# An LSTM and a spiking layer in one loop: chunks of 4 steps, input products in other steps, o in unit form

## The chip, the cores and the metric

The kernel runs on one core of a Trainium2 chip. The metric is device time in microseconds (us) of the whole program; a smaller number is better. Five engines take part: TensorE (PE in the rows; its weight loads are PEld), VectorE (DVE), ScalarE (ACT), GpSimd (POOL), and SyncE (SP), which issues DMAs. Each engine runs its own program in order, and engines wait for each other by counting semaphores.

## The reference

Two recurrent layers run over a sequence of 1024 steps, batch 2, width 256, each added to its input:

```
a = xW_t + h @ Wh                      # xW = x @ Wx + b, gates i, f, o, g of 256 each
c = sigmoid(f) * c + sigmoid(i) * tanh(g)
h = sigmoid(o) * tanh(c)               # layer 0; y = x + h
u = al * (u - s) + (1 - al) * (y_t @ W.T + s @ V0)   # V0: V with a zero diagonal
s = (u > 1)                            # layer 1; out = y + s
```

Everything is float32. `h` starts from `cond`, as do `u` and `s`. Step t of layer 0 needs step t-1, and so does step t of layer 1; layer 1 can run some steps behind layer 0.

## The kernel before

One program, 1024 LSTM steps in chunks of `STEPS` = 8, with the spiking layer `LAG` = 9 steps behind in the same loop. Two layouts occur. In "rows" a result is [batch and step rows x units]: the state is the stationary operand, the weights move, and VectorE turns 32x32 blocks (`STREAM_TRANSPOSE`) to bring the result to "units" (units on partitions), in which the state lives. In "unit form" the weights are stationary and the state moves, and the result needs no turn.

TensorE, per step (`pe_step`): wait for h (`h_ready`); `product` (L168, 16 pairs of weight load and matmul in the trace) for f and i in rows, `product_g` (L177, 32 pairs) for g in unit form, `product` for o in rows; once per chunk, at step 0, the product of y for the spiking layer into `wy_ps`; then `pe_rec` (L209), the recurrent product of the spikes, into `rec_ps`. At the last step of a chunk `pe_seed` (L186) follows: bias and x products for all 8 steps of the next chunk go into the gates' banks (`f_ps`, `i_ps`, `o_ps`, `g_ps`), on top of which the steps' products of h add up. The next step's f product stands behind it in TensorE's queue.

VectorE, per step (`dve_lstm`, L254): transpose f (to `ft_ps`), transpose i (to `it_ps`, a part of `unit_ps`), `scan_add` = (tf + 1) * c_half, the scan that forms c, the transpose of o to `ot` (L272), h (L278, written to `h_pad`; it waits for `h_parts`, which the o transpose and tanh(c) raise, and at step 0 for `y_ready` too), at a chunk's last step a second h for `h_kept` (L281), and c_half (L284). Then `dve_spike` (L240): transpose rec (L242), u (L248), spikes (L251). At step 0 the transpose of `wy` (L237) lies between rec and u.

ScalarE, per step (`act_chunk`, L328): tanh of f from `ft_ps` (L336), of i (L339), of g (L342), of o, all 64 columns of the rows (L345), and of c (L347).

GpSimd (`pool_chunk`, L372): y_new = h + 2x for a chunk, `decay` and `drive` for each spike step, the output, and the doubling of x for the residual (`pool_x`). SyncE loads x twice per chunk (`x_seed`, `x_res`) and stores the output.

Ahead of the loops: 24 products of zeros on TensorE, `pe_seed` for chunk 0 from a float32 bias row, the bias split into three bfloat16 parts on GpSimd, wh halved on VectorE, and `dve_prepare`, which works on the spiking layer's matrices between the first 7 steps. Each engine's loop covers one chunk per turn (`chunk_loop`, with `hint_back_edge=True`).

Of the kernel before, what the change touches and what calls it, by code (L numbers as in the profile page):

```python
# [12 lines left out]
C = 32  # L13
GROUPS = 4
# [4 lines left out]
F, I, O, G = (g * HID for g in range(GATES))  # L19
ORDER = [1, 0, 2, 3]  # L20
ZW = GATES * HID
STEPS = 8
ROWS = BATCH * STEPS
CHUNKS = TIME // STEPS
LAST = TIME - STEPS
# [3 lines left out]
EARLY = 2  # L29

G_COLS = 32
WARM_UPS, WARM_COLS = 24, 512
# [4 lines left out]
PARTS = 3  # L37
# [7 lines left out]
def build(nc, x, cond, wx, wh, bias, wt, v, eye, noteye, alpha_row, alpha_unit, out):  # L45
    with ExitStack() as ctx:
# [3 lines left out]
        def chunk_loop(engine, first):  # L50

            return nc.Fori(first, TIME, STEPS, engines=(engine,), hint_back_edge=True)

# [15 lines left out]
        bias_sb = sb("bias_sb", [PARTS * C, ZW])  # L69
        bias_rest = sb("bias_rest", [PARTS * C, ZW])  # L70
        bias_part = sb("bias_part", [PARTS * C, 2, ZW], BF16)
        bias_bf = sb("bias_bf", [PARTS * C, ZW], BF16)
        ones_first = sb("ones_first", [1, ROWS])
        idle_bf = sb("idle_bf", [128, WARM_COLS], BF16)
        ones_bf = sb("ones_bf", [PARTS * C, ROWS], BF16)
# [53 lines left out]
        cond_in = sem("cond_in")  # L129
        weights_in = sem("weights_in")  # L130
        idle_ready = sem("idle_ready")
        ones_ready = sem("ones_ready")
        bias_in = sem("bias_in")
        bias_split = sem("bias_split")
        bias_ready = sem("bias_ready")
        table_ready = sem("table_ready")
        setup = sem("setup")
        setup_done = sem("setup_done")
        x_in = sem("x_in")
        xr_in = sem("xr_in")  # L140
        seeded = sem("seeded")
# [26 lines left out]
        def product(ps, rows, left, w, start, gate=0):  # L168
            for k in range(HALVES):
# [7 lines left out]
        def product_g(right, w, cols):  # L177
            for m in range(HALVES):
                for k in range(HALVES):
                    for at in range(0, 128, G_COLS):  # L180
                        lo = G + 128 * m + at
                        last = nc.tensor.matmul(g_ps[at:at + G_COLS, m, cols], w[:, k, lo:lo + G_COLS], right(k),  # L182
                                                start=False, stop=k == HALVES - 1, skip_group_check=True)
            return last

        def pe_seed(pe, t0, done=None):  # L186

            ones, row = (ones_first, bias_sb[0:1]) if done is None else (ones_bf, bias_bf)  # L190
            pe.wait_ge(x_in, 2 * t0 + 16)
            for ps, gate, turned in ((f_ps, F, ft_ready), (i_ps, I, it_ready), (o_ps, O, o_ready)):
                if done is not None:
                    pe.wait_ge(turned, done)
                for j in range(GROUPS):
                    nc.tensor.matmul(ps[C * j:C * j + ROWS, 0:HB], ones[:, :],
                                     row[:, gate + HB * j:gate + HB * (j + 1)],
                                     start=True, stop=False, skip_group_check=True)
                product(ps, ROWS, lambda k: x_seed[:, k, :], wx_sb, False, gate)
            if done is not None:  # L200
                pe.wait_ge(scan_parts, 3 * done)
            for m in range(HALVES):
                for at in range(0, 128, G_COLS):
                    lo = G + 128 * m + at
                    nc.tensor.matmul(g_ps[at:at + G_COLS, m, :], row[:, lo:lo + G_COLS], ones[:, :],
                                     start=m == 0, stop=False, skip_group_check=True)
            product_g(lambda k: x_seed[:, k, :], wx_sb, slice(0, ROWS)).then_inc(seeded, STEPS)

        def pe_rec(pe, s, vv):  # L209

            pe.wait_ge(s_ready, vv + 1 + EARLY)
# [377 lines left out]
```

## Time and profile before

| | us |
|---|---|
| median of 3 runs | 2122.19 (2122.09 to 2124.17) |
| the profiled execution | 2120.12 |
| its span | 2118.3 |

| engine | busy us | share | instructions |
|---|---|---|---|
| TensorE matmul | 1608.3 | 76% | 113228 |
| TensorE weight load | 1430.8 | 68% | 113228 |
| VectorE | 1774.0 | 84% | 10524 |
| ScalarE | 744.5 | 35% | 5122 |
| GpSimd | 559.4 | 26% | 2575 |

The busy columns are sums over the span; waits, register operations, branches and the issue of DMAs are not counted in them. Matmuls overlap each other, so TensorE's share is not a share of its peak. The rows further down give, for single instructions, the start in us from the span's beginning, the duration, the engine, the source line, the operation and the tiles written and read, and in brackets the time that the engine stood idle before and what ended it.

### The profile page before, as it was taken

How to read it: one execution, taken by the hardware profiler on the slowest of the kernel's cores; microseconds unless marked ns; L12 is line 12 of the kernel's file. 1: busy time of each engine (PE TensorE's matmuls, PEld its weight loads, DVE VectorE, ACT ScalarE, POOL GpSimd, SP SyncE). 2: the span in 40 equal slices, each digit the busy share in tenths (PEclk: the TensorE clock that was granted, in tenths of full speed). 3: DMA queues.
4: the chain of work that ended last, by engine and by line, in shares of the span. 5: the costliest groups of instructions: out<-in, count | busy, mean ns of one | idle time of the engine just before them, and what ended most of it. 6: DMA issues, size and time to landing. Idle time of an engine off the chain costs nothing.

```text
span 2118.3 us, 258504 instructions
## 1 busy us (share of the span) xinstructions
PE 1608.3 (76%) x113228; PEld 1430.8 (68%) x113228; DVE 1774.0 (84%) x10524; ACT 744.5 (35%) x5122; POOL 559.4 (26%) x2575
## 2 busy tenths in 40 slices
PE   6777777777777777777777777777777777777776
PEld 5666666666666666666666666666666666666665
DVE  5888888888888888888888888888888888888886
ACT  2333333333333333333333333333333333333332
POOL 2222222222222222222222222222222222222222
PEclk7999999999999999999999999999999999999998
DMA  2000000000000000000000000000000000000000
GB/s 74 3 3 3 3 3 3 4 3 3 3 3 3 3 3 3 3 3 4 3 3 3 3 3 3 3 3 3 3 4 3 3 3 3 3 3 3 3 3 4
DMA packets 56722, 10.25 MB, mean 5 GB/s; under 512 B 55712, under 2 KB 55840, under 8 KB 56448
## 3 DMA queue, kind: packets, MB, share of 16 engines
q1 hardware_dynamic: 56160, 9.46, 2.4%
q10 hardware_dynamic: 544, 0.53, 0.1%
q8 instruction: 14, 0.23, 0.0%
q14 instruction: 4, 0.03, 0.0%
HBM read 7.87 MB, written 2.10 MB: 5 GB/s over the span
## 4 chain that ended last, share of the span: by engine, by line
DVE 70%; ACT 15%; issue 12%; PE 2%; DVEq 1%; DMA 0%; ACTq 0%; POOLq 0%; POOL 0%
DVE ft_ps L259 13%; DVE ot L272 10%; DVE rec L242 10%; DVE ft_ps L266 9%; DVE u L248 8%; ACT scan_add L339 6%; DVE c_half L284 5%; ACT tf L336 5%; DVE unit_ps L259 4%; DVE h_pad L278 3%; DVE spikes L251 3%; ACT scan_mul L342 3%; DVE scan_add L262 2%; DVE wy L237 1%; ACT ft_ps L347 1%
## 5 line engine op out<-in xcount | busy, mean ns | idle before, releaser
L172 PE MATMUL f_ps<-wh_sb,h_pad 128*16 128x64 f32 x16384 | 430.2, 223 | 492.0 <-DVE h_pad L278 488.6
L172 PEld LDWEIGHTS f_ps<-wh_sb,h_pad 128*16 128x16 f32 x16384 | 251.0, 96 | 660.1 <-DVE h_pad L278 656.4
L336 ACT ACTIVATE tf<-ft_ps 128x4 f32<-128x4 f32 x1024 | 178.2, 174 | 1224.8 <-DVE ft_ps L259 1224.8
L351 POOL TENSOR_TENSOR decay<-u,a_unit 128x4 f32<-128x4 f32 x1024 | 205.5, 201 | 1254.6 <-DVE u L248 1239.6
L182 PE MATMUL g_ps<-h_pad,wh_sb 128*32 128x2 f32 x32768 | 465.8, 173 | 1.1 <-issue 1.1
L172 PE MATMUL o_ps<-wh_sb,h_pad 128*16 128x64 f32 x16384 | 457.8, 222 | 0.9 <-issue 0.9
L172 PE MATMUL rec_ps<-v_sb,spikes 128*2 128x64 f32 x16416 | 451.3, 220 | 6.4 <-DVE spikes L251 6.4
L182 PEld LDWEIGHTS g_ps<-h_pad,wh_sb 128*32 128x32 f32 x32768 | 431.8, 112 | 3.6 <-issue 3.6
L172 PE MATMUL i_ps<-wh_sb,h_pad 128*16 128x64 f32 x16384 | 420.5, 220 | 2.2 <-issue 2.2
L259 DVE STREAM_TRANSPOSE ft_ps<-f_ps 128x64 f32<-128x64 f32 x1024 | 271.8, 265 | 48.7 <-PE f_ps L172 48.0
L172 PEld LDWEIGHTS rec_ps<-v_sb,spikes 128*2 128x2 f32 x16416 | 299.6, 85 | 8.7 <-DVE spikes L251 8.7
L172 PEld LDWEIGHTS i_ps<-wh_sb,h_pad 128*16 128x16 f32 x16384 | 294.9, 98 | 0.0
L172 PEld LDWEIGHTS o_ps<-wh_sb,h_pad 128*16 128x16 f32 x16384 | 280.8, 96 | 1.1 <-issue 1.1
L266 DVE TENSOR_TENSOR_SCAN ft_ps<-scan_mul,scan_add 128x12 f32<-128x12 f32 x1024 | 196.1, 191 | 84.9 <-ACT scan_mul L342 4.7
L259 DVE STREAM_TRANSPOSE unit_ps<-i_ps 128x64 f32<-128x64 f32 x1024 | 261.1, 255 | 4.2 <-PE i_ps L172 4.1
L272 DVE STREAM_TRANSPOSE ot<-unit_ps 128x64 f32<-128x64 f32 x1024 | 256.1, 250 | 4.9 <-ACT unit_ps L345 4.8
L242 DVE STREAM_TRANSPOSE rec<-rec_ps 128x64 f32<-128x64 f32 x1024 | 247.8, 242 | 6.8 <-PE rec_ps L172 6.8
L355 POOL TENSOR_TENSOR drive<-decay,wy 128x4 f32<-128x4 f32 x1024 | 205.5, 201 | 93.6 <-DVE wy L237 5.3
L262 DVE SCALAR_TENSOR_TENSOR scan_add<-tf,c_half 128x4 f32<-128x4 f32 x1024 | 172.0, 168 | 60.0
L345 ACT ACTIVATE unit_ps<-o_ps 128x64 f32<-128x64 f32 x1024 | 216.2, 211 | 4.7 <-PE o_ps L172 4.6
L251 DVE TENSOR_SCALAR spikes<-u 128x4 f32<-128x4 f32 x1024 | 174.3, 170 | 35.0
L278 DVE SCALAR_TENSOR_TENSOR h_pad<-ot,ft_ps 128x4 f32<-128x4 f32 x1024 | 162.7, 159 | 45.9
(79 smaller groups left out, 1737.8 us busy)
## 6 DMA issues: line engine op xcount, KB each, us to landing
x_seed<-x SPq DMA_DIRECT2D x128, 16.0 KB, 1.6
x_res<-x SPq DMA_DIRECT2D x128, 16.0 KB, 1.6
out<-out_unit SPq DMA_DIRECT2D x128, 16.0 KB, 1.4
wx_sb<-wx SPq DMA_DIRECT2D x1, 1024.0 KB, 6.5
wh_sb<-wh SPq DMA_DIRECT2D x1, 1024.0 KB, 8.6
bias_sb<-bias ACTq DMA_DIRECT2D x1, 384.0 KB, 4.2
wt_sb<-wt SPq DMA_DIRECT2D x1, 256.0 KB, 8.7
v_sb<-v SPq DMA_DIRECT2D x1, 256.0 KB, 9.3
```

Source lines behind the costliest of these rows:

```text
L172: last = nc.tensor.matmul(ps[C * j:C * j + rows, 0:HB], left(k), w[:, k, lo:lo + HB], start=start and k == 0, stop=k == HALVES - 1, skip_g ...
L182: last = nc.tensor.matmul(g_ps[at:at + G_COLS, m, cols], w[:, k, lo:lo + G_COLS], right(k), start=False, stop=k == HALVES - 1, skip_group_ ...
L242: nc.vector.transpose(rec[:, :, :].rearrange("p k c -> p (k c)"), rec_ps[:, 0:HALVES * C]).then_inc(u_parts, 1)
L251: nc.vector.tensor_scalar(spikes[:, :, slot, :], by_half(u[:, :]), THRESHOLD, None, ALU.is_gt).then_inc(s_ready, 1)
L259: nc.vector.transpose(unit, ps[:, 0:HB]).then_inc(ready, 1)
L262: nc.vector.scalar_tensor_tensor(out=scan_add[:, :, 2], in0=tf[:, :], scalar=1.0, in1=c_half[:, :], op0=ALU.add, op1=ALU.mult).then_inc(sc ...
L266: nc.vector.tensor_tensor_scan(ft_bank[:, HB:HB + 3 * KB], scan_mul[:, :, :].rearrange("p m s -> p (m s)"), scan_add[:, :, :].rearrange("p ...
L272: nc.vector.transpose(ot[:, :], o_rows).then_inc(h_parts, 1)
L278: nc.vector.scalar_tensor_tensor(out=h_of((s + 1) % STEPS), in0=gate_o, scalar=1.0, in1=by_half(c_tanh), op0=ALU.add, op1=ALU.mult).then_i ...
L336: nc.scalar.activation(by_half(tf[:, :]), batch_rows(ft_ps), ACT.Tanh, scale=0.5).then_inc(forget_parts, 1)
L345: nc.scalar.activation(o_rows, o_ps[:, 0:HB], ACT.Tanh, scale=0.5).then_inc(o_ready, 1)
L351: nc.gpsimd.tensor_tensor(decay[:, :], u[:, :], a_unit[:, :], ALU.mult).then_inc(decay_ready, 1)
```

## The change

- `STEPS` is 4 (before: 8), so `LAG` is 5, and `EARLY` 1; `ROWS` is 8.
- o is multiplied in unit form like g (`product_unit`); ScalarE's tanh of o takes 4 columns of this step and writes `to` in units. The o transpose is gone.
- `pe_seed` is gone but for chunk 0 (`pe_first_seeds`). The x products of the next chunk (`pe_x`, rows, two spare banks `gi_ps` and `yfo_ps`, 16 pairs each) are made behind `pe_rec`: half of G at step 0, the rest of G and F at step 1, O and I at step 2 (`pe_next`). VectorE turns G and O between the scan and h of steps 2 and 3, and ScalarE copies F and I out at the head of steps 2 and 3. GpSimd adds the bias to all four. At the chunk's end ScalarE copies the four into the gates' banks, on which the first products of h of the next chunk wait (`f_set`, `i_set`, `g_set`, `o_set`).
- The transpose of wy lies between the scan and h of step 1.
- f is transposed into SBUF (`ft`), no longer into PSUM.
- h waits for `o_ready` and for `tanh_ready`. At step 0 the wait for `y_ready` is in front of `scan_add`.
- x is loaded once per chunk into `x_load`; GpSimd keeps the old `x_seed` as `x_keep` and doubles the new. wh is no longer halved; the scales of the tanhs are halved instead.
- The matrices of the spiking layer are prepared on GpSimd, but for wt on VectorE. The bias is loaded three times (a row, lines, units) and doubled, on ScalarE and GpSimd.
- 14 products of zeros ahead of the first seeds, 4 behind, and 3, 2, 1 and 3 in the first four steps; in the loop one per chunk, at step 3, ahead of rec's.
- The order in which ScalarE takes the gates stays f, i, g, o.
- VectorE's loop covers 12 chunks per turn and ScalarE's 8; the others one.

```diff
...
-STEPS = 8
+STEPS = 4
 ROWS = BATCH * STEPS
 CHUNKS = TIME // STEPS
...
 LAG = STEPS + 1
-EARLY = 2
...
+EARLY = 1
...
+DVE_CHUNKS, DVE_FIRST, ACT_CHUNKS = 12, 4, 8
...
+        def pe_y(pe, t0):
+            pe.wait_ge(y_ready, t0)
+            pe.wait_ge(wt_ready, HALVES)
+            pe.wait_ge(o_turned, t0)
+            product(yfo_ps, ROWS, lambda k: y_new[:, k, :], wt_sb, True).then_inc(wy_summed, STEPS)
+        def pe_next(pe, s, t0, first=False):
+            if s == 0:
+                pe.wait_ge(x_doubled, t0 + 2 * STEPS)
+                pe.wait_ge(i_taken, t0)
+                pe_x(gi_ps, G, (0,))
+            if s == 1:
+                pe_x(gi_ps, G, (1,)).then_inc(g_multiplied, STEPS)
+                if not first:
+                    pe.wait_ge(wy_ready, t0)
+                pe_x(yfo_ps, F).then_inc(f_multiplied, STEPS)
+            if s == 2:
+                pe.wait_ge(f_taken, t0 + STEPS)
+                pe_x(yfo_ps, O).then_inc(o_multiplied, STEPS)
+                pe.wait_ge(g_turned, t0 + STEPS)
+                pe_x(gi_ps, I).then_inc(i_multiplied, STEPS)
+        def pe_rec(pe, s, vv, zeros=0):
             pe.wait_ge(s_ready, vv + 1 + EARLY)
+            pe_zeros(zeros)
             product(rec_ps, BATCH, lambda k: spikes[:, k, (s - 2) % STEPS, :], v_sb, True).then_inc(rec_summed, 1)
...
+        def pe_lstm(pe, t0, s, first=False):
+            t, at = t0 + s, BATCH * s
+            new = s == 0 and not first
+            pe.wait_ge(h_ready, t + 1)
+            if new:
+                pe.wait_ge(f_set, t0)
+            product(f_ps, ROWS, lambda k: h_left(s, k, at), wh_sb, False, F).then_inc(f_summed, 1)
+            if new:
+                pe.wait_ge(i_set, t0)
+            product(i_ps, ROWS, lambda k: h_left(s, k, at), wh_sb, False, I).then_inc(i_summed, 1)
+            if new:
+                pe.wait_ge(g_set, t0)
+            product_unit(g_ps, lambda k: h_of(s)[:, k, :], wh_sb, G, slice(at, at + BATCH)).then_inc(g_summed, 1)
+            if new:
+                pe.wait_ge(o_set, t0)
+            product_unit(o_ps, lambda k: h_of(s)[:, k, :], wh_sb, O, slice(at, at + BATCH)).then_inc(o_summed, 1)
...
-        def dve_lstm(dve, s, t, spiking):
-            gate_o = ot[:, :].rearrange("p (k r) -> p k r", r=C)[:, :, BATCH * s:BATCH * (s + 1)]
-            for ps, unit, summed, ready in ((f_ps, ft_ps, f_summed, ft_ready),
-                                            (i_ps, it_ps, i_summed, it_ready)):
-                dve.wait_ge(summed, t + 1)
-                nc.vector.transpose(unit, ps[:, 0:HB]).then_inc(ready, 1)
+        def dve_lstm(dve, s, t0, spiking):
+            t = t0 + s
+            gate_o = by_half(to[:, :])
+            dve.wait_ge(f_summed, t + 1)
+            nc.vector.transpose(ft[:, :], f_ps[:, 0:HB]).then_inc(ft_ready, 1)
+            dve.wait_ge(i_summed, t + 1)
+            nc.vector.transpose(it_ps, i_ps[:, 0:HB]).then_inc(it_ready, 1)
+            if spiking and s == 0:
+                dve.wait_ge(y_ready, t)
             dve.wait_ge(forget_parts, 2 * (t + 1))
...
+            if spiking and s == 1:
+                dve_wy(dve, t0)
+            if s == 2:
+                dve.wait_ge(g_multiplied, t0 + STEPS)
+                dve.wait_ge(g_set, t0)
+                turn(g_next[:, :, :], gi_ps).then_inc(g_turned, STEPS)
+            if s == 3:
+                dve.wait_ge(o_multiplied, t0 + STEPS)
+                dve.wait_ge(o_set, t0)
+                turn(o_next[:, :, :], yfo_ps).then_inc(o_turned, STEPS)
             dve.wait_ge(o_ready, t + 1)
-            nc.vector.transpose(ot[:, :], o_rows).then_inc(h_parts, 1)
-            if spiking and s == 0:
-                dve.wait_ge(y_ready, t)
-            dve.wait_ge(h_parts, 2 * (t + 1))
+            dve.wait_ge(tanh_ready, t + 1)
...
+                if s == 2:
+                    act.wait_ge(f_multiplied, t0 + STEPS)
+                    act.wait_ge(f_set, t0)
+                    nc.scalar.activation(f_next[:, :], yfo_ps[:, 0:HB], ACT.Copy).then_inc(f_taken, STEPS)
+                if s == 3:
+                    act.wait_ge(i_multiplied, t0 + STEPS)
+                    act.wait_ge(i_set, t0)
+                    nc.scalar.activation(i_next[:, :], gi_ps[:, 0:HB], ACT.Copy).then_inc(i_taken, STEPS)
                 act.wait_ge(ft_ready, t + 1)
-                nc.scalar.activation(by_half(tf[:, :]), batch_rows(ft_ps),
-                                     ACT.Tanh, scale=0.5).then_inc(forget_parts, 1)
+                nc.scalar.activation(by_half(tf[:, :]), batch_rows(ft[:, :]),
+                                     ACT.Tanh, scale=0.25).then_inc(forget_parts, 1)
...
-                nc.scalar.activation(o_rows, o_ps[:, 0:HB], ACT.Tanh, scale=0.5).then_inc(o_ready, 1)
+                nc.scalar.activation(by_half(to[:, :]), o_ps[:, :, lo:hi],
+                                     ACT.Tanh, scale=0.25).then_inc(o_ready, 1)
                 act.wait_ge(c_ready, t + 1)
-                nc.scalar.activation(c_tanh, scan[:, :, 2], ACT.Tanh, scale=0.5).then_inc(h_parts, 1)
-        def pool_drive(pool, slot, vv):
+                nc.scalar.activation(c_tanh, scan[:, :, 2], ACT.Tanh, scale=0.5).then_inc(tanh_ready, 1)
+            act.wait_ge(f_next_ready, t0 + STEPS)
+            nc.scalar.activation(f_ps[:, 0:HB], f_next[:, :], ACT.Copy).then_inc(f_set, STEPS)
+            act.wait_ge(i_next_ready, t0 + STEPS)
+            nc.scalar.activation(i_ps[:, 0:HB], i_next[:, :], ACT.Copy).then_inc(i_set, STEPS)
+            act.wait_ge(g_next_ready, t0 + STEPS)
+            nc.scalar.activation(g_ps, g_next[:, :, 0:ROWS], ACT.Copy).then_inc(g_set, STEPS)
+            act.wait_ge(o_next_ready, t0 + STEPS)
+            act.wait_ge(o_ready, t0 + STEPS)
+            nc.scalar.activation(o_ps, o_next[:, :, 0:ROWS], ACT.Copy).then_inc(o_set, STEPS)
...
+            for n in range(2, DVE_FIRST):
+                dve_chunk(dve, True, True, True, STEPS * n)
+            with chunk_loop(mybir.EngineType.DVE, STEPS * DVE_FIRST, DVE_CHUNKS) as t0:
+                for n in range(DVE_CHUNKS):
+                    dve_chunk(dve, True, True, True, t0 + STEPS * n)
...
+            pe_first_seeds(pe)
+            pe_zeros(WARM_SEEDS)
+            pe.wait_ge(wh_in, 16)
+            for s in range(STEPS):
+                pe_lstm(pe, 0, s, True)
+                pe_zeros((3, 2, 1, 3)[s])
+                pe_next(pe, s, 0, True)
             with chunk_loop(mybir.EngineType.PE, STEPS) as t0:
-                pe_chunk(pe, True, True, True, t0 - STEPS, end)
-                pe_chunk(pe, True, True, True, t0, body)
-            pe_chunk(pe, True, True, False, LAST, end)
-            pe_chunk(pe, False, True, False, TIME, range(STEPS))
-            pe_rec(pe, STEPS, TIME - 1)
+                for s in range(STEPS):
+                    pe_lstm(pe, t0, s)
+                    pe_rec(pe, s, t0 + s - LAG, 1 if s == STEPS - 1 else 0)
+                    if s == 0:
+                        pe_y(pe, t0)
+                    pe_next(pe, s, t0)
...
```

## Rows read from the trace of the kernel before

**Rows 1.** The page: granted clock, instruction queue, chain that ended last, a GpSimd group

```profile
PEclk7999999999999999999999999999999999999998
...
q8 instruction: 14, 0.23, 0.0%
...
DVE 70%; ACT 15%; issue 12%; PE 2%; DVEq 1%; DMA 0%; ACTq 0%; POOLq 0%; POOL 0%
...
L351 POOL TENSOR_TENSOR decay<-u,a_unit 128x4 f32<-128x4 f32 x1024 | 205.5, 201 | 1254.6 <-DVE u L248 1239.6
```

**Rows 2.** Instructions in order of time, a plain step: start us, us, engine, line, operation, out<-in

```profile
1008.38 0.16 DVE L278 SCALAR_TENSOR_TENSOR h_pad<-ot,ft_ps 128x4 f32<-128x4 f32 x1
...
1008.59 0.42 PE L172 MATMUL f_ps<-wh_sb,h_pad 128*16 128x64 f32 x16 [0.55 <-DVE h_pad L278]
...
1008.83 0.41 PE L172 MATMUL i_ps<-wh_sb,h_pad 128*16 128x64 f32 x16
...
1009.05 0.44 PE L182 MATMUL g_ps<-h_pad,wh_sb 128*32 128x2 f32 x31
...
1009.10 0.27 DVE L259 STREAM_TRANSPOSE ft_ps<-f_ps 128x64 f32<-128x64 f32 x1
...
1009.30 0.27 DVE L259 STREAM_TRANSPOSE unit_ps<-i_ps 128x64 f32<-128x64 f32 x1
...
1009.33 0.23 PE L172 MATMUL o_ps<-wh_sb,h_pad 128*16 128x64 f32 x1
...
1009.40 0.17 ACT L336 ACTIVATE tf<-ft_ps 128x4 f32<-128x4 f32 x1 [1.10 <-DVE ft_ps L259]
...
1009.60 0.17 ACT L339 ACTIVATE scan_add<-unit_ps 128x4 f32<-128x4 f32 x1
...
1009.67 0.17 ACT L342 ACTIVATE scan_mul<-g_ps 128x4 f32<-128x4 f32 x1
...
1009.87 0.19 DVE L266 TENSOR_TENSOR_SCAN ft_ps<-scan_mul,scan_add 128x12 f32<-128x12 f32 x1
...
1010.05 0.25 DVE L272 STREAM_TRANSPOSE ot<-unit_ps 128x64 f32<-128x64 f32 x1
...
1010.10 0.16 ACT L347 ACTIVATE ft_ps<-ft_ps 128x4 f32<-128x4 f32 x1
...
1010.33 0.16 DVE L278 SCALAR_TENSOR_TENSOR h_pad<-ot,ft_ps 128x4 f32<-128x4 f32 x1
```

**Rows 3.** Instructions in order of time: a chunk's two boundaries and the steps behind them

```profile
1000.02 0.16 DVE L278 SCALAR_TENSOR_TENSOR h_pad<-ot,ft_ps 128x4 f32<-128x4 f32 x1
...
1003.36 0.27 DVE L259 STREAM_TRANSPOSE ft_ps<-f_ps 128x64 f32<-128x64 f32 x1
...
1004.06 0.19 DVE L266 TENSOR_TENSOR_SCAN ft_ps<-scan_mul,scan_add 128x12 f32<-128x12 f32 x1
...
1016.19 0.16 DVE L278 SCALAR_TENSOR_TENSOR h_pad<-ot,ft_ps 128x4 f32<-128x4 f32 x1
...
1016.81 0.42 PE L172 MATMUL f_ps<-wh_sb,h_pad 128*16 128x64 f32 x16
...
1018.26 0.25 DVE L272 STREAM_TRANSPOSE ot<-unit_ps 128x64 f32<-128x64 f32 x1
...
1018.61 0.16 DVE L278 SCALAR_TENSOR_TENSOR h_pad<-ot,ft_ps 128x4 f32<-128x4 f32 x1
```

**Rows 4.** Instructions in order of time: the head, the loop's end and the tail

```profile
14.96 0.63 PE L172 MATMUL f_ps<-wh_sb,h_pad 128*16 128x64 f32 x16 [3.34 <-DVEq L516]
...
61.45 0.16 DVE L278 SCALAR_TENSOR_TENSOR h_pad<-ot,ft_ps 128x4 f32<-128x4 f32 x1
...
2101.04 0.22 PE L172 MATMUL i_ps<-wh_sb,h_pad 128*16 128x64 f32 x1 [2.22 <-issue]
...
2110.60 0.61 PE L172 MATMUL rec_ps<-v_sb,spikes 128*2 128x64 f32 x16 [0.77 <-DVE spikes L251]
...
2111.98 0.61 PE L172 MATMUL rec_ps<-v_sb,spikes 128*2 128x64 f32 x16 [0.77 <-DVE spikes L251]
```

More of the change, by code:

```diff
@@ L48, in sb, with chunk_loop @@
             return ctx.enter_context(nc.sbuf_tensor(name, shape, dtype))
-        def chunk_loop(engine, first):
-            return nc.Fori(first, TIME, STEPS, engines=(engine,), hint_back_edge=True)
+        def chunk_loop(engine, first, chunks=1):
+            return nc.Fori(first, TIME, STEPS * chunks, engines=(engine,), hint_back_edge=True)
         def bank(name):
@@ L166, in build, with product @@
         out_stored = sem("out_stored")
-        def product(ps, rows, left, w, start, gate=0):
-            for k in range(HALVES):
+        def product(ps, rows, left, w, start, gate=0, halves=range(HALVES)):
+            for k in halves:
                 for j in range(GROUPS):
@@ L183, in product_g, with pe_first_seeds @@
                                                 start=False, stop=k == HALVES - 1, skip_group_check=True)
             return last
[L186 to L194, printed above, removed]
+        def pe_first_seeds(pe):
+            pe.wait_ge(x_doubled, STEPS)
+            for ps, gate in ((f_ps, F), (i_ps, I)):
@@ L202, in pe_seed @@
[L202 to L209, printed above, removed]
+            for ps, gate in ((g_ps, G), (o_ps, O)):
+                for m in range(HALVES):
+                    for j in range(GROUPS):
+                        lo = gate + 128 * m + C * j
+                        nc.tensor.matmul(ps[C * j:C * (j + 1), m, :], bias_row[:, lo:lo + C], ones[:, :],
+                                         start=m == 0, stop=False, skip_group_check=True)
+                last = product_unit(ps, lambda k: x_seed[:, k, :], wx_sb, gate, slice(0, ROWS))
@@ new lines, in pe_first_seeds, with pe_x @@
+            last.then_inc(first_seeded, 1)
+        def pe_x(ps, gate, halves=range(HALVES)):
+            for k in halves:
+                for j in range(GROUPS):
+                    cols = wx_sb[:, k, gate:gate + HID]
+                    if gate in (F, I):
+                        cols = cols[:, HB * j:HB * (j + 1)]
+                    else:
+                        cols = cols.rearrange("p (m n) -> p m n", m=HALVES)[:, :, C * j:C * (j + 1)]
+                    last = nc.tensor.matmul(ps[C * j:C * j + ROWS, 0:HB], x_seed[:, k, :], cols,
+                                            start=k == 0, stop=k == HALVES - 1, skip_group_check=True)
+            return last
@@ new lines, in pe_zeros @@
+        def pe_zeros(n, cols=WARM_COLS):
+            for i in range(n):
+                nc.tensor.matmul(rec_ps[0:C, 0:cols], idle_bf[:, 0:C], idle_bf[:, 0:cols], start=True, stop=True,
+                                 skip_group_check=True)
+        def pe_y(pe, t0):
[18 more added lines that the diff above has]
+                pe_x(gi_ps, I).then_inc(i_multiplied, STEPS)
@@ L241, in dve_spike @@
             dve.wait_ge(rec_summed, vv + 1 + EARLY)
[L242 to L243 removed]
+            turn(rec[:, :, :], rec_ps).then_inc(u_parts, 1)
             dve.wait_ge(u_parts, 2 * (vv + 1))
[L245 to L247 removed]
             nc.vector.tensor_tensor(by_half(u[:, :]), rec[:, :, 0:BATCH], by_half(drive[:, :]),
@@ L567 @@
     eye = np.eye(HID, dtype=np.float32)
+    by_gate = b.reshape(GATES, HID)[ORDER]
     arrays = {
```

376 lines of the change are left out of this document (190 added, 186 removed).

## The prediction

> **What bounds the kernel now.** I read the page first, then the chain that ended last, then the instructions of one plain step in order of time, then those of the step behind a chunk's seeds, and last the two ends of the span. The chain [rows 1] is VectorE for 70% and ScalarE for 15%, with matmuls at 2%: this is one long serial loop through a small state, and what counts is the time from one `h_pad` to the next, 1024 times. The granted TensorE clock is 90% or more in 38 of the 40 slices [rows 1], so the steady stretch needs no correction for it.
>
> A plain step [rows 2] lasts 1010.33 - 1008.38 = 1.95 us. It goes: h at 0; f product issued at 0.21, i product at 0.45 (0.24 behind f), g at 0.67, o at 0.95; transpose of f at 0.72 and of i at 0.92; tanh of i at 1.22; tanh of g 0.07 later, back to back; scan at 1.49; tanh(c) at 1.72; next h at 1.95. Two paths arrive almost together: the one over the i product, and the one over VectorE's own queue (h, c_half, rec, u, spikes, then the f transpose). The f and i path is the later one by about 0.07: in a step where TensorE had its products long ready, f transpose to scan took 1004.06 - 1003.36 = 0.70 [rows 3], here it takes 0.77 [rows 2]. The o transpose starts 0.18 behind the scan and h starts 0.03 behind its end (1010.30 to 1010.33); tanh(c) ended at 1010.26, so the o transpose costs only some 0.03.
>
> A chunk of 8 steps lasts 1016.19 - 1000.02 = 16.17 us [rows 3], which is 8 x 1.95 = 15.6 and 0.57 more. Most of it lies in the step behind the seeds: its f product is issued at 0.62 behind h instead of 0.21, because bias and x products of the next 8 steps (`pe_seed`) stand ahead of it on TensorE, and h to h takes 1018.61 - 1016.19 = 2.42, 0.47 over. The other 0.1 is the step after it, where the transpose of wy stands between rec and u. Per step the kernel runs at 16.17 / 8 = 2.021.
>
> **What the change removes.** (1) The seeds leave their place in front of h's product: the x products are made in row form into spare banks, in steps 0 to 2 of the chunk before, behind rec, and ScalarE writes the sums into the gates' banks at the chunk's end. (2) wy's transpose moves from between rec and u to between scan and h in step 1. (3) The o transpose goes: o is multiplied in unit form like g. So the 0.57 per 8 steps goes, unless something new is late; and 0.03 per step with the o transpose.
>
> **What it adds, step by step of a chunk of 4.** TensorE: f, i, g, o and rec need 0.24 + 0.22 + 0.28 + 0.28 (o is now 32 pairs like g) + 0.24 = 1.26 of issue, from 0.21 to 1.47 [rows 2]. Step 0 adds the y product and half of G, 0.24 + 0.12, to 1.83; the next f may be issued at 1.99 + 0.21 = 2.20: hidden by 0.37. Step 1 has the other half of G (to 1.59), then waits for the transpose of wy, which stands behind the scan: started some 0.12 to 0.18 behind it and 0.25 long, it ends at 1.86 to 1.92; F's product then takes until 2.15 to 2.21: hidden or 0.01 late. Step 2 has O (to 1.71), waits for the transpose of G, which lies at the same place, then I: the same 2.15 to 2.21. Step 3 has a product of zeros of 512 columns, about 0.21, to 1.68: hidden. If these covers are gone each late product costs its 0.24 less what is left, per chunk. I take 0.02 per chunk for all of it, bounds 0 and 0.15.
>
> ScalarE: copies of F and I out of their banks at the head of steps 2 and 3 (ready at about 0.4, so done by 0.7, ahead of tf at 1.02), four copies into the banks at the end of the chunk, from about 1.8 on. The f copy is done at about 2.05 and TensorE wants the bank at 2.20; i and g follow with 0.1 each and are wanted 0.24 and 0.46 later; o waits for GpSimd's bias on the turned O, about 0.3 behind the next h, and is wanted at 0.95. All hidden. GpSimd in step 0 now has y_new, a copy and a doubling of x ahead of the drive of the last spike: about 0.4 + 5 x 0.3 = 1.9 (its small operations take 0.20 [rows 1]; 0.3 leaves room for a wait and more elements), against u at 1.99 + 0.49 = 2.48. Hidden by 0.6. VectorE's three turns lie where the o transpose lay, in its wait for tanh(c).
>
> The new waits. h (line 278) now waits for two semaphores, `o_ready` and `tanh_ready`, in every step. The trace has one such place: in the step behind the seeds h also waits for `y_ready`, long there. There h starts 1018.61 - (1018.26 + 0.25) = 0.10 behind the end of the o transpose, against 0.03 in the plain step [rows 2, 3]: 0.07 for the second wait, though it had nothing to wait for. Queued behind h are c_half, rec, u, spikes, and all of TensorE waits for it. So h comes at 1010.10 + 0.16 (tanh(c)) + 0.03 (ScalarE to VectorE, as from tanh(g)'s end to the scan) + 0.07 = 1010.36, where the plain step had 1010.33: the second wait eats what the o transpose gave and some 0.035 more. Bounds: 0 and 0.08 for the wait, so a plain step of 1.915 to 1.995; I take 1.985, as the one row that shows the same instruction with two waits says 0.07. In step 0 `scan_add` has two waits as well (`y_ready`, `forget_parts`), and VectorE's path starts 0.07 later there, as the second h (`h_kept`, line 281) now comes every 4 steps just ahead of it. The f transpose is then at 0.79, and scan at 0.79 + 0.70 + 0.07 = 1.56 where the plain step has 1.49: 0.07 late, and 0.06 if the transpose into SBUF is as much shorter as rec's is. I take 0.06, bounds 0.03 and 0.11.
>
> tanh of f now reads SBUF instead of PSUM, on that same path. The plain step's slack of 0.07 covers it in steps 1 to 3. "VectorE: DVE Perf Modes" of the Trainium skill, in the section on the TRN2 errata, has ScalarE 52 cycles slower from SBUF than from PSUM, which at its 1.2 GHz is an estimated 0.04 us; with it in step 0 alone the sum below would be 10 us higher. No row here shows a tanh of f from SBUF in the loop.
>
> **Sum.** Chunk of 4: 4 x 1.985 + 0.06 + 0.02 = 8.02, or 2.006 per step against 2.021. Over the 1008 steps behind h at 61.45 [rows 4], which is the 16th: 15 us less (2022 against 2037, and the 2.2 us of a fetch at the loop's end remain). The tail behind the last h runs rec to spikes at 1.38 a step [rows 4], and the lag falls from 9 steps to 5: 4 x 1.38 = 5.5 less. The head: the first f product is at 14.96, and 16 steps take until 61.45, as the clock is at half for most of it. The change drops wh's halving, but needs three bias loads, a copy on ScalarE and a doubling on GpSimd ahead of its seeds, which I put at step 0 two us later; it then fills TensorE with zeros, so I take 2.3 for the first 4 steps instead of 2.7, then 2.1, and 4.5 for first fetches of code: 17 + 9 + 25 + 4.5 = 56, 5.5 less; bounds 12 less and 3 more. Together 15 + 5.5 + 5.5 = 26 less than the profiled execution's 2120.1 us (span 2118.3 and 1.8 around it): 2094. The median of the runs, 2122.2, is 0.1% over that execution, which I leave aside.
>
> **Rivals.** A: the second wait costs nothing, as the sequencer has it behind it while VectorE waits for tanh(c). Then a chunk is 4 x 1.915 + 0.02 = 7.68, 0.34 less than mine, 86 us over 252 chunks: 2008. For it: the idle time is there. Against it: the place in the trace was one with idle time too. With half the price, 2050.
>
> B, the slower one: code. VectorE's loop body grows from 8 steps to 12 chunks, 48 steps of 10 counted instructions and the waits and register operations besides, so 480 and more where there were 80. In the trace TensorE stood for 2.22 us with nothing to wait for when it left its loop [rows 4], and the instruction queue moved 14 packets with 0.23 MB in the whole span [rows 1], 16 KB each, so a loop that has once been run was not fetched again. If VectorE's body does not stay whole, the back edge costs such a stall each time: 21 x 2.2 = 46 us, and the time is 2140. It turns the change to a loss from 26 / 21 = 1.3 us per back edge on. "Advanced Engine Details and Errata" of the Trainium skill, section ISA Cache, states 32 KB for engines other than TensorE, in two lines of 256 instructions; by that the body does not stay whole. Against it: VectorE would need 16 KB of new code only once in many steps, so that only the jump itself is exposed, and the loop is asked for with `hint_back_edge`.
>
> C: a turn behind two waits (steps 2 and 3) starts only when the scan has ended, at 1.49 + 0.19 + 0.07, ends at 2.0 and pushes h to 2.10: 0.11 twice per chunk, 55 us: 2149. Against it: these two waits were long satisfied.
>
> D: the seeds' stall is not gone, because a bank is set too late or F's and I's products are pushed past h: 0.2 to 0.4 per chunk more, 2145 to 2195. The budgets above speak against it.
>
> **Chances.** Forecast 0.50 (its own range 2070 to 2112, from the bounds of the small terms), A with its half-way case 0.16, B 0.20, C 0.08, D 0.06. What a measurement of this kernel can tell from no change is about 0.2%, 4 us. Faster: forecast and A, and a little of B at a smaller stall, less the upper end of the forecast: 0.68; within 0.2%: 0.08; slower: 0.24. Range 2030 to 2148: it leaves out the far half of A, most of D and a part of C.
>
> **What would show it.** In the changed profile: plain steps (h to h) of 1.99 and tanh(c)'s end to h at 0.11; step 0 at 2.05; f products at 0.21 behind h in all four steps, so no idle VectorE in front of the f transpose; no idle stretch of over a us on VectorE once per 48 steps; tail of about 10.5 us behind the last h. I am wrong if tanh(c) to h is 0.04 (A), if idle of issue shows on VectorE at its back edge (B), if h in steps 2 and 3 is later than in step 1 (C), or if f products start later than 0.25 behind h (D).

## The result, and the profile after it

The changed kernel takes 2105.9 us (median of 4 runs, 2104.6 to 2107.6), the kernel before 2122.7 beside it: a ratio of 0.9917, 95% interval 0.9902 to 0.9932. That is faster by 0.8%, inside the range, with 2094 predicted. The profiled execution has a span of 2105.0 against 2118.3. The starts of h cut the two spans into three parts:

| us | before | after | difference | forecast |
|---|---|---|---|---|
| until the 16th h | 61.45 | 65.01 | +3.6 | -5.5 |
| 1008 steps from there to the last h | 2040.9 | 2029.7 | -11.2 | -15 |
| behind the last h | 16.0 | 10.4 | -5.6 | -5.5 |
| span | 2118.3 | 2105.0 | -13.3 | -26 |

The page after, the lines that answer to [rows 1]:

```profile
PEclk7999999999999999999999999999999999999999
...
q14 instruction: 130, 1.06, 0.2%
q8 instruction: 9, 0.15, 0.0%
...
L350 DVE SCALAR_TENSOR_TENSOR h_pad<-to,unit_ps 128x4 f32<-128x4 f32 x1024 | 162.2, 158 | 159.6 <-ACT unit_ps L415 120.0
```

A new line leads: an instruction queue with 130 packets and 1.06 MB (it had 4 packets before), over the whole span. And h now waits 120.0 us for tanh(c).

One plain step in order of time (step 1 of a chunk; it answers to [rows 2]):

```profile
1009.14 0.16 DVE L350 SCALAR_TENSOR_TENSOR h_pad<-to,unit_ps 128x4 f32<-128x4 f32 x1 [0.29 <-ACT unit_ps L415]
...
1009.36 0.41 PE L199 MATMUL f_ps<-wh_sb,h_pad 128*8 128x64 f32 x16
...
1009.87 0.25 DVE L321 STREAM_TRANSPOSE ft<-f_ps 128x64 f32<-128x64 f32 x1
...
1010.15 0.21 ACT L403 ACTIVATE tf<-ft 128x4 f32<-128x4 f32 x1 [1.11 <-DVE ft L321]
...
1010.36 0.18 ACT L406 ACTIVATE scan_add<-unit_ps 128x4 f32<-128x4 f32 x1
...
1010.43 0.17 ACT L409 ACTIVATE scan_mul<-g_ps 128x4 f32<-128x4 f32 x1
...
1010.63 0.19 DVE L333 TENSOR_TENSOR_SCAN unit_ps<-scan_mul,scan_add 128x12 f32<-128x12 f32 x1
...
1010.86 0.16 ACT L415 ACTIVATE unit_ps<-unit_ps 128x4 f32<-128x4 f32 x1
...
1011.12 0.16 DVE L350 SCALAR_TENSOR_TENSOR h_pad<-to,unit_ps 128x4 f32<-128x4 f32 x1 [0.15 <-ACT unit_ps L415]
```

Scan at 1.49 behind h, as in [rows 2]; tanh(c) ends at 1011.02 and h starts 0.10 later, where 0.03 was usual. The step is 1.98.

Steps 2 to 3 and the boundary of a chunk (they answer to [rows 3]):

```profile
1005.14 0.16 DVE L350 SCALAR_TENSOR_TENSOR h_pad<-to,unit_ps 128x4 f32<-128x4 f32 x1
...
1005.16 0.41 PE L241 MATMUL gi_ps<-wx_sb,x_seed 128*8 128x64 f32 x16
1005.39 0.41 PE L199 MATMUL f_ps<-wh_sb,h_pad 128*8 128x64 f32 x16
...
1007.14 0.16 DVE L350 SCALAR_TENSOR_TENSOR h_pad<-to,unit_ps 128x4 f32<-128x4 f32 x1
...
1007.36 0.41 PE L199 MATMUL f_ps<-wh_sb,h_pad 128*8 128x64 f32 x16 [0.34 <-DVE h_pad L350]
...
1009.14 0.16 DVE L350 SCALAR_TENSOR_TENSOR h_pad<-to,unit_ps 128x4 f32<-128x4 f32 x1 [0.29 <-ACT unit_ps L415]
```

f behind the boundary is issued 0.22 after h, where it was 0.62: the seeds' stall is gone, and step 0 is 2.00. In step 3 the product for the next i, which had waited for the turn of G, stands in front and f comes at 0.25. Step 0 has a second wait in front of `scan_add` too, and no price for it shows. ScalarE's and VectorE's rows:

```profile
1008.22 0.20 ACT L403 ACTIVATE tf<-ft 128x4 f32<-128x4 f32 x1 [0.57 <-DVE ft L321]
```

```profile
1008.45 0.17 DVE L329 SCALAR_TENSOR_TENSOR scan_add<-tf,c_half 128x4 f32<-128x4 f32 x1
```

tanh(f) ends at 1008.42 and `scan_add` starts 0.03 later, as it does in the steps where it has one wait.

Over all steps from 64 to 1000 the commonest values are 2.00, 1.97, 1.97 and 2.00 for steps 0 to 3: 7.95 for a chunk of 4, where half a chunk of 8 was 8.09.

Once in 12 chunks, which is once per turn of VectorE's loop, four steps are longer. VectorE's instructions at three of these places:

```profile
1019.04 0.25 DVE L301 STREAM_TRANSPOSE wy<-yfo_ps 128x64 f32<-128x64 f32 x1 [0.26 <-issue]
...
1032.75 0.25 DVE L321 STREAM_TRANSPOSE ft<-f_ps 128x64 f32<-128x64 f32 x1 [0.61 <-issue]
...
1064.24 0.25 DVE L301 STREAM_TRANSPOSE rec<-rec_ps 128x64 f32<-128x64 f32 x1 [0.17 <-issue]
```

VectorE idles though nothing that it waits for is late. The steps are 2.12, 2.68 and 2.27 long (the fourth is 2.11); less the usual 1.97, 2.00, 2.00 and 1.97 this is 0.15 + 0.68 + 0.27 + 0.14 = 1.24 per turn, about 26 us in 21 turns. So 252 x 7.95 = 2003.4 and 26 make the 2029.7 of the table.

The waits of TensorE from the first h to the f product behind the 16th, first after, then before:

```profile
PE o_ps L209 <- issue: 7.4, 5, 2.0
PE yfo_ps L199 <- issue: 1.2, 1, 1.2
PE rec_ps L199 <- issue: 1.2, 1, 1.2
PE f_ps L199 <- DVE h_pad L350: 0.9, 3, 0.3
```

```profile
PE f_ps L172 <- DVE h_pad L278: 8.2, 13, 0.8
PE wy_ps L172 <- issue: 2.3, 1, 2.3
PE g_ps L182 <- issue: 1.1, 1, 1.1
PE o_ps L172 <- issue: 0.9, 1, 0.9
```

After, TensorE stands for 9.8 us with nothing to wait for, before for 4.3, and there it mostly waited for h. The 9th h shows where:

```profile
50.49 0.16 DVE L350 SCALAR_TENSOR_TENSOR h_pad<-to,unit_ps 128x4 f32<-128x4 f32 x1 [0.37 <-ACT unit_ps L415]
```

The eight steps from the first h to the 9th, in which TensorE executes its first chunk and the first turn of its loop, take 50.49 - 19.55 = 30.9, at a granted clock of 0.64 (the kernel before: 39.57 - 17.43 = 22.1, at 0.55; both lie between the clock's two levels, 1.2 and 2.4 GHz, the second close to the lower). Behind the 9th h TensorE runs instructions that it has run once; one step still takes 2.62, and the next are 1.97, while VectorE and ScalarE are still in the first turn of theirs. So the stretch goes with TensorE's first pass through its code. That is read from the trace; no run changed that code to test it.

### The profile page after: what moved, and what is told of

Same layout as the page of the kernel before. It is cut to its first block and busy times, and to the rows that moved or that the text cites. A ratio compares the mean times of both kernels' runs of the same rounds, so it can differ in the third digit from the quotient of the medians.

```text
span 2105.0 us, 311959 instructions
## 1 busy us (share of the span) xinstructions
PE 1880.0 (89%) x135610; PEld 1640.4 (78%) x135610; DVE 1668.1 (79%) x10258; ACT 1037.0 (49%) x6659; POOL 958.2 (46%) x4368
## 3 DMA queue, kind: packets, MB, share of 16 engines
q14 instruction: 130, 1.06, 0.2%
## 5 line engine op out<-in xcount | busy, mean ns | idle before, releaser
L199 PE MATMUL f_ps<-wh_sb,h_pad 128*8 128x64 f32 x16384 | 421.8, 220 | 147.3 <-DVE h_pad L350 133.8
L403 ACT ACTIVATE tf<-ft 128x4 f32<-128x4 f32 x1024 | 210.7, 206 | 608.5 <-DVE ft L321 608.5
L209 PE MATMUL o_ps<-h_pad,wh_sb 128*32 128x2 f32 x32768 | 484.3, 174 | 7.4 <-issue 7.4
L199 PEld LDWEIGHTS f_ps<-wh_sb,h_pad 128*8 128x8 f32 x16384 | 245.0, 89 | 262.0 <-DVE h_pad L350 241.0
L199 PE MATMUL i_ps<-wh_sb,h_pad 128*8 128x64 f32 x16384 | 418.9, 220 | 0.0
L209 PEld LDWEIGHTS o_ps<-h_pad,wh_sb 128*32 128x32 f32 x32768 | 398.4, 108 | 7.8 <-issue 7.8
L199 PEld LDWEIGHTS i_ps<-wh_sb,h_pad 128*8 128x8 f32 x16384 | 286.2, 90 | 0.0
L241 PE MATMUL gi_ps<-wx_sb,x_seed 128*8 128x64 f32 x8192 | 258.8, 220 | 24.9
L321 DVE STREAM_TRANSPOSE ft<-f_ps 128x64 f32<-128x64 f32 x1024 | 255.9, 250 | 29.0 <-PE f_ps L199 15.0
L241 PE MATMUL yfo_ps<-wx_sb,x_seed 128*8 128x64 f32 x8192 | 210.5, 220 | 27.6 <-DVE wy L301 9.5
```

What stands on the lines that cost most here:

```text
L209: last = nc.tensor.matmul(ps[C * j:C * (j + 1), m, cols], w[:, k, lo:lo + C], right(k), start=False, stop=k == HALVES - 1, skip_group_chec ...
L241: last = nc.tensor.matmul(ps[C * j:C * j + ROWS, 0:HB], x_seed[:, k, :], cols, start=k == 0, stop=k == HALVES - 1, skip_group_check=True)
L321: nc.vector.transpose(ft[:, :], f_ps[:, 0:HB]).then_inc(ft_ready, 1)
L403: nc.scalar.activation(by_half(tf[:, :]), batch_rows(ft[:, :]), ACT.Tanh, scale=0.25).then_inc(forget_parts, 1)
```

## The experiments

Two theories stood. **Theory 1**: the change gains more than 13 us in the loop, and two new prices eat it, the second wait in front of h (0.07 each step) and the fetches of VectorE's long body. **The rival**: the steps are bound elsewhere (the i path, VectorE's queue), and the waits and fetches are hidden.

**One wait in front of h.** Both tanh raise one semaphore.

```
-            dve.wait_ge(o_ready, t + 1)
-            dve.wait_ge(tanh_ready, t + 1)
+            dve.wait_ge(tanh_ready, 2 * (t + 1))
```

> The changed kernel, but ScalarE's tanh of o and tanh of c raise the same semaphore, and h waits for that one alone. Theory 1, the second wait delays h by 0.07 us in each step: the gap from tanh(c)'s end to h falls from 0.10 to 0.03, 1024 x 0.07 = 72 us, less some 0.04 in the two steps of each chunk where F's and I's products would now push the f product (256 x 2 x 0.04 = 20): 2105.9 - 72 + 20 = about 2054. Theory 2, the gap is the time in which VectorE gets ScalarE's result and has nothing to do with the number of waits: 2106, gap still 0.10.

Measured 2060.2, ratio 0.9707 (0.9690 to 0.9723): 46 us less than after. Steps 1.97, 1.90, 1.90, 2.00. The price was 0.07 a step where it was on the path; step 3 stays at 2.00, as its f product is now issued 0.32 behind h.

**The two waits the other way about.** The same two waits, the late one written first.

```
-            dve.wait_ge(o_ready, t + 1)
             dve.wait_ge(tanh_ready, t + 1)
+            dve.wait_ge(o_ready, t + 1)
```

> The changed kernel with the two waits in front of h written in the other order, tanh_ready first and o_ready second; both are still waited for. If the number of waits is what costs, 2106 and a gap of 0.10. If it matters which of the two comes last in time, namely that the late one must be the one written first, about as e1: 2054 and a gap of 0.03. If neither wait costs (theory 2): 2106.

Measured 2059.4, ratio 0.9705 (0.9689 to 0.9721), the same as with one wait. ScalarE's and VectorE's rows of one step:

```profile
1003.75 0.16 ACT L415 ACTIVATE unit_ps<-unit_ps 128x4 f32<-128x4 f32 x1
```

```profile
1003.53 0.19 DVE L333 TENSOR_TENSOR_SCAN unit_ps<-scan_mul,scan_add 128x12 f32<-128x12 f32 x1
...
1003.95 0.16 DVE L350 SCALAR_TENSOR_TENSOR h_pad<-to,unit_ps 128x4 f32<-128x4 f32 x1
```

tanh(c) ends at 1003.91, h starts 0.04 later, not 0.10. So it isn't the number of waits that costs, but their order. The traces show what the order changes. The wait written first is carried by h itself, and the one written second is a semaphore instruction of its own, which VectorE executes ahead of h. In the kernel after, that instruction is the wait for tanh(c): it runs from 1009.08 to 1009.10, behind tanh(c)'s end at 1009.04, and only then does h start, at 1009.14. With the order exchanged it is the wait for tanh of o: it is through at 1003.77, while tanh(c) still runs, and h starts by the wait that it carries.

**The kernel before with a second, satisfied wait** ahead of the late one, in steps 1 to 7.

```
+            if s > 0:
+                dve.wait_ge(o_ready, t + 1)
             dve.wait_ge(h_parts, 2 * (t + 1))
```

> The kernel before, with a wait for o_ready (long satisfied, as the o transpose has waited for it) written ahead of the wait for h_parts in front of h, in steps 1 to 7 of each chunk. Theory 1: 0.07 in each of 896 steps, 63 us more, 2186; the gap from the end of the o transpose to h becomes 0.10 in all steps. Theory 2 (the 0.10 of step 0 has to do with y_ready or with the seeds): no change, 2122.

Measured 2182.5, ratio 1.0285 (1.0268 to 1.0302): 60 us more in 896 steps, 0.067 each, near the 63 expected. Here the o transpose ended at 1001.48:

```profile
1001.23 0.25 DVE L272 STREAM_TRANSPOSE ot<-unit_ps 128x64 f32<-128x64 f32 x1
...
1001.58 0.16 DVE L280 SCALAR_TENSOR_TENSOR h_pad<-ot,ft_ps 128x4 f32<-128x4 f32 x1
```

The gap is 0.10, as at the chunk boundary in [rows 3].

**The kernel before with its own pair swapped** (step 0 only: `h_parts` first, `y_ready` second).

```
+            dve.wait_ge(h_parts, 2 * (t + 1))
             if spiking and s == 0:
                 dve.wait_ge(y_ready, t)
-            dve.wait_ge(h_parts, 2 * (t + 1))
```

> The kernel before with its only pair of waits ahead of h (y_ready, then h_parts, in step 0) written the other way about, the late one first. Theory 1 (each pair with the late wait last costs 0.07): 127 chunks x 0.07 = 9 us less, 2113.5. Theory 2 (step 0's h is not bound by that wait): 2122.

Measured 2108.8, ratio 0.9946 (0.9929 to 0.9963), 12 us less. In the trace the 1008 steps took 10 us less (on the mean step 0 is 2.355 for 2.416 and step 1 is 2.023 for 2.050), and the 16th h came 2.4 earlier, which no wait explains. Two exchanged lines in the old kernel are thus worth 10 us where the whole change gained 11.2 in the same steps.

**The late wait first ahead of `scan_add` too** (step 0: `forget_parts`, then `y_ready`), added to the swapped waits.

> The changed kernel with both pairs of waits in the other order: tanh_ready ahead of o_ready in front of h, and in step 0 forget_parts ahead of y_ready in front of scan_add. Both waits of each pair are still there. The first pair alone gave 2059.4. Step 0 is still 1.97 there against 1.90 and 1.91 for steps 1 and 2. If its 0.06 is the second wait of scan_add: 256 x 0.06 = 15 us less, 2044. If it is the later start of VectorE's path behind the second h: no change, 2059.

Measured 2056.3, ratio 0.9689 (0.9673 to 0.9705), 3 us less than without, and step 0 unchanged at 1.97. The saving isn't told from none. `scan_add` is what the scan waits for in step 0, but there was nothing to take from it: it starts 0.03 behind tanh(f) in both orders. In the kernel after, the trace has the wait for `y_ready` on a register instruction that VectorE executes at 1008.07, well ahead of tanh(f)'s end; no semaphore instruction stands between tanh(f) and `scan_add`. So in these runs a pair of waits has the price only where the late one is the semaphore instruction of its own.

**VectorE's body of one chunk** in place of 12 (`DVE_CHUNKS` 1, `DVE_FIRST` 2).

> The changed kernel with a loop body of 1 chunk for VectorE instead of 12. Theory 1, VectorE's code does not stay whole and is fetched again in each turn of 96.7 us, at 0.61 + 0.26 + 0.17 and some 0.1 of idle time by issue: these go, and so do most of the 130 instruction packets; 21 x 1.2 = 25 us less, 2081, if the back edge itself hides behind the wait for f. If a back edge costs 0.1 of VectorE's own time in each of 254 chunks, 25 us come back: 2106, without the long steps of 2.68. Theory 2, the long steps come from something else that meets every 96 us (a DMA, ScalarE's own loop): they stay, 2106.

Measured 2167.1, ratio 1.0211 (1.0194 to 1.0228): 61 us slower than after, outside both expectations, which had the back edge at 0.1 us or hidden. The page shows that nothing is fetched again, and VectorE's rows show what is paid in its place:

```profile
q14 instruction: 4, 0.03, 0.0%
```

```profile
1003.49 0.17 DVE L314 TENSOR_SCALAR spikes<-u 128x4 f32<-128x4 f32 x1
1003.95 0.25 DVE L321 STREAM_TRANSPOSE ft<-f_ps 128x64 f32<-128x64 f32 x1 [0.29 <-issue]
```

From spikes to the f transpose 0.46, usually 0.10: the back edge itself costs 0.36, at each of 254 chunks, and step 0 is 2.35 for 2.00, so nearly all of it is on the path. So 254 x 0.36 = 91 came and 26 of fetches went: 65, near the 61 measured.

**VectorE's body of 6 chunks.**

```
-DVE_CHUNKS, DVE_FIRST, ACT_CHUNKS = 12, 4, 8
+DVE_CHUNKS, DVE_FIRST, ACT_CHUNKS = 6, 4, 8
```

> The changed kernel with a body of 6 chunks for VectorE. The body of 12 lost 1.2 us per turn to fetches, 0.68 of it at the back edge, and was fetched again in each turn; the body of 1 was not fetched again but lost 0.36 at each back edge. If half the body stays whole: 42 x 0.36 = 15 us where 21 x 1.2 = 25 us were, 2096, and the instruction packets fall from 130 to under 20. If it does not: 42 x 0.68 or more and some of the small ones, 29 us or more, 2110 to 2120, and the packets stay above 100.

Measured 2105.7, ratio 0.9921 (0.9905 to 0.9938): no change. The instruction queue is down to 7 packets and the long step at the turn is 2.41, so 42 turns x 0.41 = 17 replaced 26. Most of the missing 9 are in step 0, which is 2.07 in nearly half the chunks. The cause is in VectorE's and GpSimd's rows; here u lasts 0.23:

```profile
1038.09 0.22 POOL L469 TENSOR_TENSOR y_new<-h_pad,x_keep 128x16 f32<-128x16 f32 x1 [0.26 <-DVE h_pad L353]
1038.09 0.23 DVE L311 TENSOR_TENSOR u<-rec,drive 128x4 f32<-128x4 f32 x1
```

In the kernel after, the same pair at one chunk is 0.16 for u, and it is y_new that is long:

```profile
1007.63 0.16 DVE L311 TENSOR_TENSOR u<-rec,drive 128x4 f32<-128x4 f32 x1
1007.63 0.25 POOL L469 TENSOR_TENSOR y_new<-h_pad,x_keep 128x16 f32<-128x16 f32 x1 [0.26 <-DVE h_pad L353]
```

The two start within 0.01 of each other, and one of them pays. In the kernel after it is never u (no u over 0.17 in 968), here it is u some 106 times. By the traces of all runs of the changed kernel the time between the two starts decides. Where u starts at most 5 ns behind y_new, or up to 22 ns ahead of it, u keeps its 0.16 and y_new is longer (0.23 to 0.26 in place of 0.22). Where u starts 7 to 70 ns behind, u is the longer one, and it ends 0.24 behind y_new's start whatever the distance.

**ScalarE takes g ahead of i.** Before and after it takes i first ([rows 2]).

```
+                act.wait_ge(g_summed, t + 1)
+                nc.scalar.activation(by_half(scan_mul[:, :, 2]), g_ps[:, :, lo:hi],
+                                     ACT.Tanh, scale=0.5).then_inc(scan_parts, 1)
                 act.wait_ge(it_ready, t + 1)
...
```

> The changed kernel with ScalarE taking g ahead of i. In it ScalarE has a slot between tf (0.28 to 0.49 behind the f transpose) and i (0.49 on, as i waits for its transpose). If g's products are there by then, g moves into the slot, i is the last of the three, and the scan comes 0.03 to 0.05 earlier: up to 1024 x 0.05 = 50 us less, 2056. If g's products come only behind i's transpose, g holds i up in ScalarE's queue: the scan comes up to 0.05 later, 2156. The rows have g's last product start at 0.22 behind the f transpose and last 0.17, so ready at about 0.44: close to the end of the slot. I expect 2075.

Measured 2115.6, ratio 0.9969 (0.9957 to 0.9982), 10 us slower than after, where 2075 was expected. The groups of u, g first and then after:

```profile
L311 DVE TENSOR_TENSOR u<-rec,drive 128x4 f32<-128x4 f32 x1024 | 180.1, 176 | 35.3
```

```profile
L311 DVE TENSOR_TENSOR u<-rec,drive 128x4 f32<-128x4 f32 x1024 | 167.0, 163 | 35.3
```

The u's are 13 us longer, and steps 1 to 3 are within 0.01 of the same (steps 1 and 2 are 1.967 for 1.973). Of 241 chunks, 201 have a u of 0.22 or 0.23; there y_new starts at 1060.60 and u at 1060.61. So the order of g and i seemed to act through this meeting alone, which the next run tests.

**g ahead of i, with each late wait first.**

> The sixth run's kernel (2056.3) with ScalarE taking g ahead of i. In the run with g first, step 0 was 2.06 in place of 2.00, and VectorE's u took 0.23 in place of 0.16 just in the steps in which GpSimd's y_new began 0.01 ahead of it. Theory 1 (the order of g and i costs nothing by itself; it only moved that meeting): here y_new begins 0.06 behind u, and the time stays at 2056 within 4 us, with u at 164 ns on the mean. Theory 2 (g first delays step 0 by 0.06 by its own path): 2066 or more, with u at 164 ns.

Measured 2049.5, ratio 0.9663 (0.9647 to 0.9679), against 0.9689 (0.9673 to 0.9705) with i first: not slower, u at 163 ns. So the loss was the meeting's. Without it g first even gains a little: the 1008 steps take 1975.2 for 1981.4, as steps 0 to 2 are each some 0.008 shorter (1.963, 1.896 and 1.896 for 1.971, 1.904 and 1.903). The intervals of the two ratios still overlap, so the gain rests on the traces, in which the earlier pair shows the same sign. "SBUF — State Buffer" of the Trainium skill, section Who interferes with whom, says of such a pair that a VectorE tensor_tensor with both inputs in SBUF contends with GpSimd's reads, and that the order of issue decides which of the two blocks. u reads `rec` and `drive`, both in SBUF, and the trace agrees: u is 0.23 where y_new started 0.01 ahead of it, and 0.16 where it started 0.06 behind.

**Without the products of zeros** in TensorE's first chunk.

```
-            pe_zeros(WARM_SEEDS)
...
-                pe_zeros((3, 2, 1, 3)[s])
```

> The changed kernel without the products of zeros behind the first seeds and in the first four steps (13 of 14 behind the warm-up; the 14 ahead of the seeds and those in the loop stay). The 16th h came at 65.0 us. If the head is bound by the first fetch of TensorE's code (eight idle stretches of 0.9 to 2.0 us by issue): no more than 2 us change, 2104 to 2107, at a lower granted clock in the first 30 us. If the zeros kept the clock up and that pays: 5 to 9 us more, as 8 steps at 2.7 instead of 2.0: 2112.

Measured 2109.0, ratio 0.9938 (0.9922 to 0.9955). The 16th h comes at 62.14, but a u of the long kind returns (57 of them, most with a step 0 of 2.07), and the end is not earlier. The head's steps stay at 2.5 to 5.6: the zeros don't make the head. Its 16th h lay between 61.5 and 65.0 in the profiled executions of the kernels that change no TensorE code, so up to 3 us there tell nothing, and the +3.6 of the table is of the same size as that spread.

**The best from all this: a body that is kept, and the late waits first.** `DVE_CHUNKS` 7 (some 62 instructions a chunk, register and wait instructions included, so 434).

> The kernel after with each late wait written first, as in the sixth run (2056.3), and VectorE's loop body of 7 chunks (some 434 instructions of 64 bytes, 28 KB) in place of 12 (47 KB): 36 turns in place of 21. Theory 1 (a body of 12 chunks is fetched anew in each turn, some 1.0 us for each of 21 turns = 21 us; a body of 7 is kept, and each back edge costs 0.4 us, 36 x 0.4 = 14): 2048, counting 1.5 us of the head that the body of 6 gave back; the instruction queue carries few packets, and one long step stands in each 28. Theory 2 (turns cost the same whatever the body): 36 x 1.0 = 36, 2071.

Measured 2047.3, ratio 0.9654 (0.9638 to 0.9670), 7 to 9 us below the body of 12. Its waits of VectorE between 100 and 2030, and its instruction queue:

```profile
DVE ft L321 <- issue: 12.5, 35, 0.4
```

```profile
q14 instruction: 6, 0.05, 0.0%
```

**A body of 9 chunks** (556 instructions), all else the same.

> The same with a body of 9 chunks (some 556 instructions, 36 KB) and 28 turns. If the bound on what is kept lies between 28 and 36 KB (as the Trainium skill, page Advanced Engine Details and Errata, section ISA Cache, has it at 32 KB), the body is fetched anew as with 12: 28 x 1.0 = 28 us of stalls, 2063, and the instruction queue carries some 28 x 4 packets. If it is kept whole: 28 x 0.4 = 11 us, 2046, and few packets.

```profile
DVE ft L321 <- issue: 16.9, 27, 0.7
```

```profile
q14 instruction: 143, 1.17, 0.2%
```

Measured 2058.5, ratio 0.9707 (0.9691 to 0.9723). The stall at the turn is 0.6 to 0.7 in place of 0.4, more places between the turns are long (0.13 to 0.16 each), and every turn fetches. The bound lies between 434 and 556 instructions. By "Advanced Engine Details and Errata" of the Trainium skill, section ISA Cache, engines other than TensorE hold two lines of 256; the runs agree, with 6 packets for 434 instructions and 143 for 556.

## Why the prediction was right, and where not

**The sign and the range: right**, and of the rivals B's mechanism is real beside the forecast's: its own sign, idle time by issue at VectorE's back edge, is there. That the total came within 12 us of 2094 is in part luck: in the loop a gain of 19 and a loss of 26 that the sum did not have nearly cancel, as shown below.

**The second wait: right in size** (0.067 in the old kernel, 0.07 in the new; h at 0.10 behind tanh(c), where 0.11 was written). Its condition was not seen: it is the order of the two waits. Rival A (it costs nothing) is false of the kernel as it was written; with the order exchanged it is true for 46 us, not for the 86 that it had, as step 3 then gains nothing and step 0 only 0.03.

**The plain step: right within 0.01** (1.975 for 1.985). **Step 0: over-sized.** It was to be 2.045 and is 2.00. The sum charged 0.07 for the second wait of `scan_add`, which costs nothing there: `scan_add` starts 0.03 behind tanh(f) with it as without it, and the scan comes at 1.51 behind h, not 1.56. Step 3, put at 1.985, is 2.00, the "0.02 per chunk" of the late products. A chunk of 7.95 instead of 8.02 made the loop 19 us better than forecast.

**The code: the step that failed in the loop.** The sum put VectorE's fetches at nothing and left them to rival B. They are there, at 1.24 us per turn rather than B's 2.2, and B's own break-even was 1.3: so 26 us, and they took the 19 that the chunks had won over the forecast, and 8 more (2029.7 for 2022; the table has only 4 of these, as the 1008 steps of the kernel before were 2040.9 and not the 2037 of the sum). The argument against B, that only the jump is exposed, was half right: of 1.24 us, 0.68 stands at the jump, where a kept body pays 0.4 as well. Rivals C and D fell: a step with the turn of G is 1.97, and no f product is later than 0.25 behind h, but for the one at 0.36 that follows a fetch stall in each turn.

**The tail: right** (5.6 for 5.5). **The head: wrong in sign.** "2.3 for the first 4 steps, then 2.1, and 4.5 for first fetches" gave 56; it is 65.0. The steps 1 to 8 took 3.9 on the mean. The term that was mis-sized is first fetches: TensorE alone idles 9.8 us by issue where the sum had 4.5. That is 5.3 of the 9 us; the rest lies in steps that were longer than 2.3 and 2.1 without it, at a granted clock of 0.64 in the first eight. The o product in unit form gives TensorE 32 pairs where it had 16. That these pairs are the cause was not tried; shown is only that the zeros are not.

**i ahead of g**, which the forecast gave no price, has a small one of its own, some 6 us by the traces of the last pair. What it decided besides, in this one kernel, was which of two instructions that start together had to stand.

## What to carry to other kernels

Where an instruction needs two semaphores, write the one that comes last first; here that was 46 us of 2106, and in the old kernel some 10. Then look in the trace whether the late wait has become an instruction of its own: the pair in front of `scan_add` cost nothing in either order. Give an unrolled loop the length that is still kept whole (7 chunks, 434 instructions), not the longest: both the short body (0.36 per back edge) and the long one (1.24 per turn) lost to it. And when a harmless reordering moves the time by half a percent, look in the list of groups for an instruction whose mean has changed, before explaining it by the order.

## What the runs showed of the hardware

A satisfied wait written in front of a late one costs VectorE 0.067 to 0.07 us where the late one becomes a semaphore instruction of its own, which takes 0.02 and after which h starts 0.04 later; behind the late one it costs none that shows. VectorE's back edge shows as 0.36 us between spikes and the f transpose with a body of one chunk, and 0.38 to 0.41 with bodies of 6 and 7. A VectorE tensor_tensor of 128x4 goes from 0.16 to 0.23 when a GpSimd tensor_tensor of 128x16 starts 7 to 14 ns ahead of it; when the two starts are closer, the GpSimd one goes from 0.22 to 0.25 instead. Tanh of 128x4 on ScalarE takes 206 ns from SBUF (`tf`) and 174 ns from PSUM (`to`), 0.03 more, in the means of the page:

```profile
L403 ACT ACTIVATE tf<-ft 128x4 f32<-128x4 f32 x1024 | 210.7, 206 | 608.5 <-DVE ft L321 608.5
...
L412 ACT ACTIVATE to<-o_ps 128x4 f32<-128x4 f32 x1024 | 177.7, 174 | 52.7 <-PE o_ps L209 9.9
```

What stays open: what moves the starts of u and y_new by those few ns from one kernel to the next, how g ahead of i saves its few us, and what the unit form of o costs in the head.
